# Two maxima over all partitions: from a GpSimd all-reduce to a TensorE transpose and a VectorE maximum

## What was changed

Each of the two all-reduces is replaced. TensorE transposes the column of row maxima, read as if it were repeated 128 times, so that every partition of a PSUM buffer holds all 128 values; VectorE takes the maximum of that. For the weight the transpose is a new entry of the order behind unit 45 and uses a buffer of the scores' ring; for the activations it comes at the end of the phase into `psO[0]`. GpSimd runs no `partition_all_reduce` any more. The same edit is made on the skipped paths.

```diff
     def maximum(dve):
         dve.wait_ge(wf_in, 16)
         dve.tensor_reduce(out=found[:, 0:1], in_=wf[:, :], axis=AX_X, op=ALU.max, apply_absolute_value=True).then_inc(max_ok, 1)
 
-    def all_max(pool):
-        pool.wait_ge(max_ok, 1)
-        pool.partition_all_reduce(found[:, 1:2], found[:, 0:1], P, RMAX).then_inc(all_ok, 1)
-
-    def quantise(dve):
+    def spread(pe, rows):
+
+        pe.wait_ge(max_ok, 1)
+        pe.transpose(rows, found[:, 0:1].broadcast_to([P, P]), c.ident[:, :]).then_inc(spread_ok, 1)
+
+    def quantise(dve, rows):
+        dve.wait_ge(spread_ok, 1)
+        dve.tensor_reduce(out=found[:, 1:2], in_=rows, axis=AX_X, op=ALU.max).then_inc(all_ok, 1)
         dve.wait_ge(all_ok, 1)
...
     after[44] += [("weights_max", 0)]
+    after[45] += [("weights_spread", 0)]
     after[46] += [("weights", 0)]
...
-        elif what in ("in_turn", "in_qkv", "out_turn", "out_proj"):
+        elif what in ("in_turn", "in_qkv", "out_turn", "out_proj", "weights_spread"):
             users.append((what, m))
...
+                    elif what == "weights_spread":
+                        wait_for_slot((what, m))
+                        quant["spread"](pe, slot((what, m))[:, 0:P])
...
+                    pe.wait_ge(max_ok, 1)
+                    pe.transpose(psO[0][:, 0:P], rmax[:, 0:1].broadcast_to([P, P]), c.ident[:, :]).then_inc(max_spread, 1)
...
-                        elif event[0] == "weights_max":
-                            quant["all_max"](pool)
-                    pool.wait_ge(max_ok, 1)
-                    pool.partition_all_reduce(rmax[:, 1:2], rmax[:, 0:1], P, RMAX).then_inc(all_max, 1)
...
                     dve.tensor_reduce(out=rmax[:, 0:1], in_=amax[:, :], axis=AX_X, op=ALU.max).then_inc(max_ok, 1)
-                    dve.wait_ge(all_max, 1)
+                    dve.wait_ge(max_spread, 1)
+                    dve.tensor_reduce(out=rmax[:, 1:2], in_=psO[0][:, 0:P], axis=AX_X, op=ALU.max).then_inc(max_ok, 1)
+                    dve.wait_ge(max_ok, 2)
                     dve.tensor_scalar(c.xscale[:, 0:1], rmax[:, 1:2], 1.0 / E4M3_MAX, 1e-12, ALU.mult, ALU.max).then_inc(max_ok, 1)
-                    dve.wait_ge(max_ok, 2)
+                    dve.wait_ge(max_ok, 3)
                     dve.reciprocal(c.xscale[:, 1:2], c.xscale[:, 0:1])
```

More of the change, by code:

```diff
@@ L13 @@
 AX_X = mybir.AxisListType.X
-RMAX = bass.bass_isa.ReduceOp.max
 ds = bass.ds
@@ L679, in phase_out_first @@
         tick, tick_pool = c.sem("p3_tick"), c.sem("p3_tick_pool")
-        norm_ok, amax_ok, max_ok, all_max = (c.sem("p3_" + n) for n in ("norm_ok", "amax_ok", "max_ok", "all_max"))
+        norm_ok, amax_ok, max_ok, max_spread = (c.sem("p3_" + n) for n in ("norm_ok", "amax_ok", "max_ok", "max_spread"))
         with nc.Block() as block:
@@ L738, in _ @@
                             last.then_inc(out_ok, 1)
+                    pe.wait_ge(max_ok, 1)
+                    pe.transpose(psA[0][:, 0:P], rmax[:, 0:1].broadcast_to([P, P]), c.ident[:, :]).then_inc(max_spread, 1)
             @block.scalar
@@ L806, in _ @@
                     dve.tensor_reduce(out=rmax[:, 0:1], in_=amax[:, :], axis=AX_X, op=ALU.max).then_inc(max_ok, 1)
-                    dve.wait_ge(all_max, 1)
+                    dve.wait_ge(max_spread, 1)
+                    dve.tensor_reduce(out=rmax[:, 1:2], in_=psA[0][:, 0:P], axis=AX_X, op=ALU.max).then_inc(max_ok, 1)
+                    dve.wait_ge(max_ok, 2)
                     dve.tensor_scalar(c.xscale[:, 0:1], rmax[:, 1:2], 1.0 / E4M3_MAX, 1e-12, ALU.mult, ALU.max).then_inc(max_ok, 1)
-                    dve.wait_ge(max_ok, 2)
+                    dve.wait_ge(max_ok, 3)
                     dve.reciprocal(c.xscale[:, 1:2], c.xscale[:, 0:1])
@@ L833, in weight_quantiser @@
     found = sbuf(nc, ctx, name + "wmax", [P, 3])
-    wf_in, max_ok, all_ok, step_ok = (c.sem(name + n) for n in ("wf_in", "wmax_ok", "wall_ok", "wstep"))
+    wf_in, max_ok, spread_ok, all_ok, step_ok = (c.sem(name + n) for n in ("wf_in", "wmax_ok", "wspread_ok", "wall_ok", "wstep"))
     def load(sp):
@@ L855, in quantise @@
         to_e4m3(dve, v[:, :], bits[:, :], c.w8[:, :, :].rearrange("p k n -> p (k n)"), step_ok, 3)
-    return {"load": load, "max": maximum, "all_max": all_max, "quantise": quantise}
+    return {"load": load, "max": maximum, "spread": spread, "quantise": quantise, "all_ok": all_ok}
 def bounded_steps():
@@ L1004, in phase_first_bounded @@
         a_turned, aT_ok, out_ok, normed_ok, x_ok, norm_ok, amax_ok = (c.sem("b_" + n) for n in ("a_turned", "aT_ok", "out_ok", "normed_ok", "x_ok", "norm_ok", "amax_ok"))
-        max_ok, all_max = c.sem("b_max_ok"), c.sem("b_all_max")
+        max_ok, max_spread = c.sem("b_max_ok"), c.sem("b_max_spread")
         quant = weight_quantiser(c, ctx, "b_")
@@ L1113, in wait_for_slot @@
                         pe.wait_ge(aT_ok, m + 1)
+                    elif what == "weights_spread":
+                        pe.wait_ge(quant["all_ok"], 1)
                     else:
@@ L1365, in step @@
                     elif what == "weights":
-                        quant["quantise"](dve)
+                        quant["quantise"](dve, slot(("weights_spread", 0))[:, 0:P])
                 with c.bounded(dve):
@@ L1452, in _ @@
             def _(pool):
-                with c.unbounded(pool):
-                    quant["all_max"](pool)
                 for what, n in ORDER:
@@ L1519, in gates @@
                     last.then_inc(gates_ok, 1)
+                with c.unbounded(pe):
+                    quant["spread"](pe, psT[:, 0, 0:P])
                 pe.wait_ge(c.ssm_w_in, 48)
@@ L1647, in _ @@
                     quant["max"](dve)
-                    quant["quantise"](dve)
+                    quant["quantise"](dve, psT[:, 0, 0:P])
                 dve.wait_ge(c.ssm_w_in, 48)
```

## The computation

```python
def _quant_e4m3(t):
    amax = jnp.max(jnp.abs(t)).astype(jnp.float32)
    scale = jnp.maximum(amax / E4M3_MAX, 1e-12)
    fp8 = (t.astype(jnp.float32) / scale).astype(jnp.float8_e4m3fn)
    return (fp8, scale)

w_fp8, w_scale = _quant_e4m3(weight)          # 256 x 256
x_fp8, x_scale = _quant_e4m3(x2d)             # 4096 x 256
out2d = _scaled_mm(x_fp8, w_fp8.T, x_scale, w_scale)
...
x = x + _layernorm(_L0_attn_ref(_layernorm(x), ...))
x = x + _layernorm(_L0_ffn_ref(_layernorm(x), L0_ffn_weight))
x = x + _layernorm(_L1_attn_ref(_layernorm(x), ...))
x = x + _layernorm(_L1_ffn_ref(_layernorm(x), ...))
```

## Baseline

| what | value |
|---|---|
| median of 3 runs (lowest, highest) | 1046.2 us (1045.03, 1050.2) |
| the profiled execution's own time, and its span | 1045.48 us, 1043.7 us |
| spans of the 8 cores | 1033.3 to 1043.7 us |
| busy share: PE, ACT, DVE, POOL | 72%, 51%, 49%, 22% |
| PARTITION_ALL_REDUCE, busy time of each of the two | 0.38 us |
| granted TensorE clock from 190 to 196, 196 to 202, 202 to 210 us | 1.00, 0.74, 0.55 |
| DVE maximum of 128 x 512 (line 841) | 0.67 us |

### Profiler output for the unedited kernel

How to read it: one execution, slowest core, us unless ns; L and a number is a source line. 1 busy time by engine, 2 the same in 40 slices (tenths; PEclk the granted TensorE clock), 3 DMA queues, 4 the chain that set the end, 5 groups by cost and what they waited for, 6 DMA issues and landing times. The chain is left out here.

```text
span 1043.7 us, 12077 instructions; the slowest of 8 cores (1033.3 to 1043.7 us)
## 1 busy us (share of the span) xinstructions
PE 747.1 (72%) x4382; PEld 290.4 (28%) x4392; DVE 511.4 (49%) x1007; ACT 528.3 (51%) x577; POOL 225.6 (22%) x284
## 2 busy tenths in 40 slices
PE   0424999598999899989802886666448480799897
PEld 0211342133323342323301322222034120343335
DVE  0400345265435644445266479999865070465023
ACT  0013768576697659778501399888404200345410
POOL 0003424352345424544311000000015500000001
PEclk9956999898999989999855879999678755799989
DMA  3511311210121012200022000000002432000000
GB/s 89 153 43 51 89 30 46 83 41 12 20 91 69 1 31 79 81 2 1 1 78 97 1 1 0 1 0 1 0 4 68 123 91 72 6 2 3 1 0 21
DMA packets 44467, 41.23 MB, mean 40 GB/s; under 512 B 18480, under 2 KB 37040, under 8 KB 43988
## 3 DMA queue, kind: packets, MB, share of 16 engines
q1 hardware_dynamic: 44392, 40.29, 12.9%
HBM read 33.01 MB, written 7.27 MB: 39 GB/s over the span
## 5 line engine op out<-in xcount | busy, mean ns | idle before, releaser
L1223 ACT ACTIVATE b_E<-b_psS,itau 128x1024 f32<-128x1024 f32 (+1 forms) x320 | 308.1, 1036 | 117.1 <-PE b_psS L1129 58.9
L1129 PE MATMUL b_psS<-b_Q,b_K 98*128 98x512 f16 (+3 forms) x768 | 176.2, 345 | 43.2 <-issue 19.5
L1253 POOL TENSOR_TENSOR b_E<-b_E,visible 128x256 f32<-128x256 f32 (+1 forms) x160 | 151.8, 963 | 223.5 <-ACT b_E L1223 213.6
L1149 PE MATMUL b_psO<-b_E,b_V 128*9 128x512 f32 (+3 forms) x1408 | 149.9, 500 | 10.3 <-POOL b_E L1253 10.3
L1129 PEld LDWEIGHTS b_psS<-b_Q,b_K 98*128 98x128 f16 x768 | 62.7, 101 | 175.2 <-issue 74.2
L2426 ACT ACTIVATE ao_E<-ao_psS 128x1024 f32<-128x1024 f32 (+2 forms) x48 | 42.3, 882 | 114.1 <-PE ao_psS L2362 114.1
L124 POOL TENSOR_SCALAR p_rstd<-p_stats 128x4 f32<-128x4 f32 (+1 forms) x10 | 2.3, 228 | 411.9 <-DVE p_stats L117 411.9
L2440 DVE TENSOR_REDUCE ao_mx<-ao_psM 128x1 f32<-128x512 f32 (+1 forms) x80 | 54.4, 691 | 71.3 <-PE ao_psM L2374 38.4
L1731 PE MATMUL p_psZ<-Bp,ident_bf 128*128 128x512 bf16 x184 | 58.6, 430 | 41.7 <-DVE p_u L1822 37.1
L1283 DVE COPY b_OT<-b_psO 128x512 f32<-128x512 f32 x32 | 22.0, 686 | 120.2 <-PE b_psO L1149 120.2
L1842 DVE TENSOR_TENSOR_SCAN p_st<-p_st,p_sq 128x1024 f32<-128x1024 f32 x32 | 73.0, 2282 | 1.2 <-ACT p_sq L1783 1.2
(11 more groups left out here) (261 smaller groups left out, 1047.5 us busy)
## 6 DMA issues: line engine op xcount, KB each, us to landing
b_Q<-q SPq DMA_DIRECT2D x36, 256.0 KB
x<-in_x SPq DMA_DIRECT2D x3, 1024.0 KB, 11.4
b_Q<-q SPq DMA_DIRECT2D x24, 128.0 KB
b_K<-k SPq DMA_DIRECT2D x36, 64.0 KB
q<-b_qp SPq DMA_DIRECT2D x16, 128.0 KB
k<-p_k_parts SPq DMA_DIRECT2D x4, 384.0 KB, 3.0
x<-k SPq DMA_DIRECT2D x3, 384.0 KB
v<-p_vx SPq DMA_DIRECT2D x2, 544.0 KB, 3.2
```

The source lines that it names most:

```text
L1129: last = pe.matmul(out[:, h, :], K[g][0:ROWS, 0, kt * P:(kt + 1) * P], Q[g][0:ROWS, h0 + h, qc * CH + q0:(qc + 1) * CH], start=True, stop= ...
L1149: last = pe.matmul(psO[s % 2][row:row + M, q0:CH], v[:, kt, 0, :], e[:, h, :], start=kt == 0, stop=kt == (qc + 1) * TPC - 1)
L1223: act.activation(view(E[t % E_RING], B_JOBS[t]), view(slot(("scores", t)), B_JOBS[t]), ACT.Exp, scale=c.itau[:, 2:3]).then_inc(e_ready, 1)
L1253: last = pool.tensor_tensor(e, e, c.visible[:, :].unsqueeze(1).broadcast_to([P, B_JOBS[t][2], P]), ALU.mult)
```

## A guess before measuring

The prediction took a chain through GpSimd, not the maximum's arithmetic, as the bound where the change acts. Gains of 10.8, 4.2 and 7.2 us sum to 22.2 us: 1046.2 - 22.2 = 1024.0 us, 8 times in 10 between 1019 and 1034 us.

## Timing with the edit

| | before | after |
|---|---|---|
| median (lowest, highest) of 4 runs each | 1048.2 us (1045.03, 1054.73) | 1019.95 us (1019.38, 1020.88) |
| profiled execution's own time, and its span | 1045.48 us, 1043.7 us | 1020.88 us, 1019.1 us |
| spans of the 8 cores | 1033.3 to 1043.7 us | 1006.6 to 1019.1 us |
| busy time of POOL | 225.6 us | 224.8 us |

What follows compares the result with a forecast made beforehand.

Steps and rivals of the forecast that it cites:

- The stall of TensorE near 196 us: At the weight's maximum, TensorE's 10.3 us idle wait for the masked tile behind GpSimd's all-reduce was to go.
- Slower matmuls behind the stall: Matmuls right behind TensorE's stall, at granted clock 0.55 from 202 to 210 us, were to get about 1.5 us faster.
- 10.8 us for the whole place: Predicted gain around the weight's maximum: 10.3 us stall plus 1.5 us slower matmuls, less about 1 us for the ring.
- An extra user of the scores' ring: The weight's transpose, sharing the scores' ring of three buffers, was to cost about 1 us.
- The end of the phase: VectorE's 5.4 us wait for the activations' all-reduce was to become 1.2 us by transpose and maximum, gaining 4.2 us.
- The next phase's first GpSimd work: GpSimd's late start on a cast that ended at 552.28 us, taken up at 559.51, was to go, gaining 7.2 us.
- Paid by the next ordinary GpSimd instruction: After an all-reduce, the pause was read as a cost of having run it, falling on GpSimd's next ordinary instruction.
- The rival that the pauses of 8.10 and 7.2 us belong to GpSimd's instruction supply and stay: Both GpSimd pauses stay: 1042 us, or 1048 us if ring waits exceed the end's 4.2 us; no separate chance given.

## Afterwards

### Why the prediction was right, and where its terms were off

The main cause of the measured gain: GpSimd no longer has its functions changed over to the all-reduce and back, twice. Each change left it idle for 6.3 to 8.1 us in the slowest core's trace, and around both all-reduces TensorE or VectorE stood still for it. With an all-reduce added to the changed kernel whose result nothing reads, the stretch around it (from the weight's row maximum to VectorE's next eviction, median of the eight cores) went back from 8.3 to 18.7 us, exactly as long as in the kernel before.

The predicted time was 1024.0 us with a range of 1019 to 1034 us; 1019.95 us was measured. Step by step:

- **The stall of TensorE near 196 us would go: right.** The prediction put 10.3 us on it, from one core. The eight cores' stalls lie between 8.3 and 10.8 us, with a median of 9.3 us. Its reading was only half of the cause, though: it blamed the 8.10 us behind the all-reduce as the cost of having run it. GpSimd is lost from the first change at 189.2 us to the mask product at 204.02 us, 14.8 us, and the way in (6.3 us) is as much of it as the way back. The traces show both; no run took only one of them away there, so how the stall divides between them stays open. The way in alone also explains the end of the phase, below.
- **Slower matmuls behind the stall, 1.5 us: there, its size not isolated.** The granted clock of 202 to 210 us is 1.00 (2.4 GHz) where it had been 0.55 after TensorE's idle time, and a score matmul (98x512) that took 0.38 us before the stall took 0.61 us right behind it. From the weight's row maximum to the second eviction by VectorE the kernel became 11.7 us shorter (medians of the cores), 2.4 us more than the stall of 9.3 us. The prediction had 1.5 - 1 = 0.5 us beyond its stall. That its 10.8 us for the whole place came near 11.7 us is in part luck: the stall was put 1.0 us above the cores' median, and the rest 1.9 us too low.
- **An extra user of the scores' ring, 1 us lost: too dear.** The weight's transpose took 0.32 us and the next scores began 0.22 us after it had started, with no wait of TensorE for VectorE or ScalarE between them.
- **The end of the phase, 5.4 - 1.2 = 4.2 us: low for the slowest core, a little high for most.** From the end of the row maxima to the start of `xscale` the kernel after needs 0.89 us against 1.2 us estimated, and the slowest core of the kernel before needed 5.39 us (532.45 to 537.84): 4.5 us less. The median of the cores fell by 3.7 us.
- **The next phase's first GpSimd work, 7.2 us: right, slightly low.** The stretch from VectorE's first work of the phase to the reciprocal behind that GpSimd work fell by 7.8 us (medians). The change back took 6.9 to 9.0 us on the eight cores of the kernel before, and the prediction had taken it from one with 6.9 us. With the activations' maximum alone changed the kernel took 1035.5 us, and this stretch was 14.3 us instead of 21.9 us.
- **"Paid by the next ordinary GpSimd instruction": the step that failed as it was put.** A memset put between the all-reduce and that work started at once and left the pause where it was: 1050.22 against 1049.99 us. A tensor_scalar in the same place absorbed it: 1038.98 against 1048.94 us. What pays is the first instruction that needs the change, here a tensor_scalar or tensor_tensor. In the next phase the change was made behind that instruction's wait (552.5 us, the cast it waits for ended at 552.28), whereas the change to the all-reduce began at 531.0 us, 1.4 us before its input was there. The kernel lets GpSimd make the first of these waits in an instruction of its own (`wait_alone`); that this decides where the change stands was not tested.
- **The rival that the pauses of 8.10 and 7.2 us belong to GpSimd's instruction supply and stay: it did not happen.** Both went with the all-reduces. With the activations' maximum alone changed, GpSimd began the next phase's work 0.53 us behind its cast after 17.55 us of idle time.

The sum was 22.2 us. The four stretches gave 23.2 us by the medians of the cores; the slowest cores' spans differ by 24.6 us. The medians of the runs differ by 28.3 us, as the kernel before spread from 1045.03 to 1054.73 us. One term was not foreseen: in the profiled execution of the kernel before five of the eight cores, the slowest among them, ran the last projections at the lower clock level, 2.08 us for four matmuls that take 1.13 us at the upper one. In the kernel after it was two of the eight, and not the slowest. On a core at the lower level two such groups make 1.9 us of the stretch ahead of the last maximum. Timeline of TensorE, kernel before, then kernel after:

```profile
516.86 2.08 PE L1201 MATMUL b_psS<-wo,b_aT 128*128 128x256 f32 x4 [0.64 <-DVE b_aT L1333]
```

```profile
500.76 1.13 PE L1207 MATMUL b_psS<-wo,b_aT 128*128 128x256 f32 x4 [0.64 <-DVE b_aT L1340]
```

Whether the change caused that is open: one profiled execution of each kernel is few, and the count of cores at the lower level was none with the weight's maximum alone changed, four with the activations' alone, and three with the unread all-reduce added to the kernel after.

### What to carry to other kernels

The busy time of a custom GpSimd instruction is the least of its price: here 0.38 us busy stood for 14.8 us without GpSimd, and these matter only if someone waits for GpSimd then. Look for idle time marked "issue" on both sides of it, and for MODIFY_POOL_CONFIG in the view of that line. If the instruction cannot be avoided, group such instructions (the start of a second one came 0.3 us after the first), and put a tensor_scalar or tensor_tensor on GpSimd behind it at a place where nobody waits, so that the way back is paid while other engines work; in the next phase that alone was worth 0.7% of the time, 7.3 us by the ratio, with a 95% interval of 0.3% to 1.1%. A memset there was worth nothing.

For a maximum of 128 partition values, a transpose of the column read as repeated and a VectorE maximum took 0.9 us and left the result on every partition.

### What the runs showed of the hardware

- The change of configuration takes 11 to 83 ns in the sequencer's row, and the time it costs appears only as "issue" idle time of GpSimd: 6.3 and 6.4 us into the all-reduce, 8.1 and 6.9 us back to tensor_tensor and tensor_scalar in the kernel before.
- Where no all-reduce had run since the last tensor_tensor, such a row cost nothing (530.0 us, next instruction at 530.07 us).
- A memset right behind the all-reduce ran without a change back (idle for 1.36 us, with no such row before it).
- How long the way back takes varies, and the DMA engines' load does not explain it. In the kernel with the early tensor_scalar it took 7.2 to 13.2 us on the eight cores, while the next phase loaded its weights. The core with 7.4 us had its DMA engines busy for 0.76 of that time, the one with 13.2 us for 0.75. In the kernel before it took 7.0 us on a core with a share of 0.68 and 9.0 us on one with 0.23. What sets it is open.
- The Trainium skill, page GPSIMD Engine Reference, section When to use GPSIMD, calls GPSIMD the only option for a cross-partition reduce. The runs here differ for a maximum of one value per partition: TensorE and VectorE did it in 0.9 us and the kernel became 2.6% faster, and the measurement decides.
